# Recurrent block with 64 experts: transposes of the sorted segments moved, SyncE's pairs unrolled, coefficient stores on ScalarE's queue

## The diff under test

- The schedule of transposes is a table by unit (`TURN_AT`, `TURN_0`). Segment 0's coef and x move into the last three units of the first pass; the second y transpose of a segment, which stood behind the segment's last double, moves into the next segment's first double. TensorE does a turn right after a unit's gate and up, ahead of a down product; ScalarE right after the unit's silu; VectorE at the start of a unit, ahead of the product and the weight splits.
- ScalarE's queue stores a segment's coefficients right behind its copy out of PSUM; SyncE did so before, at fixed places in its order. There is one semaphore per segment.
- `order` holds one expert per element: two value loads in place of one load, a modulo and a division.
- SyncE's doubles 0 to 3 of a segment are straight code under nested conditions (0 and 1 before), and only later ones run in the loop. Two coefficient loads of the first pass are issued behind the first gate and up load of a segment's pair.
- The low parts of expert pairs 3 and 4 are made by GpSimd in segment 1 (by VectorE in segment 0 before).

The diff, cut to its core ("..." marks what is left out):

```diff
+        TURN_AT = ({0: ("coef", 1), 1: ("x", 1, 0), 2: ("coef", 2), 3: ("x", 1, 1)},
+                   {0: ("x", 2, 0), 1: ("coef", 3), 2: ("x", 2, 1), 3: ("y", 0, 0)},
+                   {0: ("x", 3, 0), 1: ("y", 0, 1), 2: ("x", 3, 1), 3: ("y", 1, 0)},
+                   {0: ("y", 1, 1), 3: ("y", 2, 0)},
+                   {0: ("y", 2, 1), 2: ("y", 3, 0), 3: ("y", 3, 1)})
...
+        TURN_0 = {N1 - 3: ("coef", 0), N1 - 2: ("x", 0, 0), N1 - 1: ("x", 0, 1)}
...
             def experts(k):
-                both = sp.value_load(order[0:1, k:k + 1], min_val=0, max_val=NE * NE - 1)
-                return [sp.snap(both % NE, min_val=0, max_val=NE - 1), sp.snap(both // NE, min_val=0, max_val=NE - 1)]
+                return [sp.value_load(order[0:1, PAIR * k + m:PAIR * k + m + 1], min_val=0, max_val=NE - 1)
+                        for m in range(PAIR)]
...
-            for a in range(5, n_uses_1):
+            for a in range(5, n_uses_1 - 2):
                 coefs_of_use(a)
...
             load_gate_up(third, 0)
+            for a in range(n_uses_1 - 2, n_uses_1):
+                coefs_of_use(a)
             sp.wait_ge(rows_out, 16 * NT)
...
-            store_coefs(0)
             load_row_coefs(2)
-            sp.wait_ge(coef_s_out, 32)
+            sp.wait_ge(coef_s_out[0], 32)
             load_s_coefs(0, 0, 0)
             load_s_coefs(0, 1, 1)
-            store_coefs(1)
+            load_rows(2)
             load_row_coefs(3)
-            load_rows(2)
...
-                if s + 1 < NS and s > 0:
-                    store_coefs(s + 1)
...
-                with sp.If(doubles[s] > 1):
-                    double(1, sp.snap(n0 + 4, min_val=N1 + 4, max_val=N1 + 4 * 80))
-                    later_doubles(sp, n0, doubles[s], lambda n, i: double(i, n), 2)
+                def nested(i):
+                    with sp.If(doubles[s] > i):
+                        double(i, sp.snap(n0 + 4 * i, min_val=N1 + 4, max_val=N1 + 4 * 80))
+                        if i < 3:
+                            nested(i + 1)
+                        else:
+                            later_doubles(sp, n0, doubles[s], lambda n, i: double(i, n), 4)
+                nested(1)
...
             def copy_segment_coefs(s):
...
                 act.activation(coef_s[s % 2][:, :], misc, ACT.Copy).then_inc(coef_s_ready, 1)
+                act.wait_ge(coef_s_ready, s + 1)
+                for a in range(2):
+                    act.dma_start(rank_by_tile[:, s, :, a, :],
+                                  coef_s[s % 2][a * NE:(a + 1) * NE, :].rearrange("r (i p) -> r i p", p=P)
+                                  ).then_inc(coef_s_out[s], 16)
...
             def double(n, s, extra, opens=False):          # VectorE
                 for u in range(4):
+                    extra(u)
...
                         low_gate_up(n + (u - 1), u // 2)
-                    extra(u)
...
             def segment(s):                                # VectorE
...
                 double(first[s], s, extra, True)
-                if s == 0:
-                    low_a(3, 0)
-                    low_a(4, 1)
                 later_doubles(dve, first[s], doubles[s], lambda n, i: double(n, s, lambda u: None))
-                if s > 0:
-                    turned_sums(s - 1, 1)
```

More of the change, by code:

```diff
@@ L207, in recurrent_block_kernel @@
         place = sb("place", [P, 2 * NE])
-        order = sb("order", [1, 2 * NPAIR], I32)
+        order = sb("order", [1, 3 * NPAIR], I32)
         level = sb("level", [P, NT])
@@ L240, in recurrent_block_kernel @@
         res = [cb_s[i // 2][:, i % 2 * BLK:(i % 2 + 1) * BLK] for i in range(4)]
+        rank_by_tile = rank_dram[0:NE].rearrange("r (s i a p) -> r s i a p", s=NS, a=2, p=P)
         ident = cst[:, C_IDENT:C_IDENT + P]
@@ L329, in recurrent_block_kernel @@
         coef_s_ready = sem("coef_s_ready")
-        coef_s_out = sem("coef_s_out")
+        coef_s_out = [sem(f"coef_s_out{s}") for s in range(NS)]
         xs_h_ready = sem("xs_h_ready")
@@ L426, in not_pool @@
             return BEHIND + 2 * sum(o < s for o in SHARING) + (min(u, 2) if s in SHARING else 0)
[L429 to L434, removed]
-            if s > 0:
-                turns += [("y", s - 1, 0), ("y", s - 1, 1)]
-        turns += [("y", NS - 1, 0), ("y", NS - 1, 1)]
+        TURN_AT = ({0: ("coef", 1), 1: ("x", 1, 0), 2: ("coef", 2), 3: ("x", 1, 1)},
[4 rows of a table added]
+        turns = [("coef", 0), ("x", 0, 0), ("x", 0, 1)] + [what for at in TURN_AT for what in at.values()]
         AT_UNIT = {12: ("add", 0), 13: ("add", 1), 14: ("back", 0), 15: ("back", 1)}
@@ L566, in _ @@
             load_a_weights(4, chosen[4])
-            for a in range(5, n_uses_1):
+            for a in range(5, n_uses_1 - 2):
                 coefs_of_use(a)
-            rank_by_tile = rank_dram[0:NE].rearrange("r (s i a p) -> r s i a p", s=NS, a=2, p=P)
+            sp.wait_ge(depth_ready, 1)
+            first, doubles = segments(sp)
             def load_rows(s):
@@ L583, in load_row_coefs @@
                              ).then_inc(xr_coef_in[s % 2], 16)
[L585 to L593, removed]
             def experts_at(k):
-                at = sp.snap(k, min_val=PA, max_val=NPAIR)
-                both = sp.value_load(order[0:1, bass.ds(at, 1)], min_val=0, max_val=NE * NE - 1)
-                return [sp.snap(both % NE, min_val=0, max_val=NE - 1), sp.snap(both // NE, min_val=0, max_val=NE - 1)]
+                return [sp.value_load(order[0:1, bass.ds(k * PAIR + m, 1)], min_val=0, max_val=NE - 1)
+                        for m in range(PAIR)]
             def pair_behind(s, i):
@@ L651, in double @@
                     if isinstance(i, int) and i == 0:
-                        sp.wait_ge(coef_s_out, 32 * (s + 1))
+                        sp.wait_ge(coef_s_out[s], 32)
                     use(j, i, n)
@@ L698, in store @@
                 sp.dma_start(out_rows[:, block_columns(k)], res[k % 4]).then_inc(res_out[k % 4], 16)
-            for p in range(3, min(8, N2 // 2)):
+            for p in range(3, N2 // 2 - 1):
                 later_b_coefs(p)
@@ L705, in _ @@
                 sp.dma_start(moe_back[:, block_columns(k)], moe_rows[:, block_columns(k)]).then_inc(moe_in[k // 2], 16)
[L706 to L709, removed]
+                if k == 1:
+                    later_b_coefs(N2 // 2 - 1)
             for k in range(NB):
@@ L968, in totals, with turn_at @@
                   .then_inc(totals_ready, 1)
+            def turn_at(what):
+                kind, *of = what
+                if kind == "coef":
+                    turn_segment_coefs(*of)
+                elif kind == "x":
+                    turn_segment(*of)
+                elif kind == "y":
+                    turn_sorted_sums(*of)
+                elif kind == "add":
+                    turn_moe(*of)
+                else:
+                    turn_back(*of)
             whole = (xh, xl)
@@ L985, in _ @@
                     totals()
+                if n in TURN_0:
+                    turn_at(TURN_0[n])
                 if n >= LAG:
@@ L988, in _ @@
                     down(n - LAG, set_of(op)[1], (n - LAG) % 4, ob, o if op is None else None)
[L989 to L992, removed]
             pe.wait_ge(depth_ready, 1)
             first, doubles = segments(pe)
-            turn_segment(0, 1)
-            turn_segment_coefs(1)
             def double(n, s, before, extra, begins=None):
@@ L1006, in double @@
                 gate_up(n, GU[0], moving, at[0], 0)
+                extra(0)
                 down(n - 3, before[0], 1, 1)
-                extra(0)
                 if begins is not None:
@@ L1011, in double @@
                 gate_up(n + 1, GU[0], moving, at[1], 1)
+                extra(1)
                 if before is RING:
@@ L1014, in double @@
                 down(n - 2, before[1], 2, 0)
-                extra(1)
                 pe.wait_ge(gu_l_ready, n - (N1 - 4))
                 gate_up(n + 2, GU[1], moving, at[0], 2)
+                extra(2)
                 down(n - 1, before[2], 3, 1)
-                extra(2)
                 gate_up(n + 3, GU[1], moving, at[1], 3)
+                extra(3)
                 pe.wait_ge(wd_l_ready, n - (N1 - 2))
@@ L1025, in double @@
                     pe.matmul(y_bank(1), zero_w[:, :], xs_h[s % 2][:, at[0]], start=True, stop=True)
-                extra(3)
             RING = (WD[0], WD[1], WD[1])
@@ L1031, in later @@
                 double(n, s, RING, lambda u: None)
[L1033 to L1037, removed]
             def segment(s):
                 def extra(u):
[L1041 to L1046, removed]
+                    if u in TURN_AT[s]:
+                        turn_at(TURN_AT[s][u])
                 last_of_first = tuple(set_of(p)[1] for _, _, p in first_units[-LAG:])
@@ L1050, in segment @@
                 later_doubles(pe, first[s], doubles[s], lambda n, i: later(n, s))
-                if s > 0:
```

(51 more changed lines are left out.)

## The program it belongs to

```python
xn = layernorm(x)                                  # 4096 tokens x 128
s = attn_ref(xn, ...)                              # spectral filter, 24-bit code, decoder
topk_idx, topk_w = route(xn, router_w, e_bias)     # 8 of 64 experts, from 4 of 8 groups
coef = zeros((T, 64)).at[arange(T)[:, None], topk_idx].add(topk_w)
g = einsum('th,ehi->tei', xn, Wg)                  # Wg, Wu: 64 x 128 x 64
u = einsum('th,ehi->tei', xn, Wu)
moe = einsum('tei,eih->th', silu(g) * u * coef[:, :, None], Wd)
shared = silu(xn @ SWg) * (xn @ SWu) @ SWd
out = x + s * silu(moe + shared)
```

## The kernel as it stood

| what | value |
|---|---|
| time, median of 3 runs | 364.62 us (364.48 to 366.72) |
| the profiled execution: time, span | 364.94 us, 363.1 us |
| TensorE matmul busy | 285.6 us (79%) |
| VectorE busy | 276.3 us (76%) |
| ScalarE busy | 186.0 us (51%) |
| GpSimd busy | 181.5 us (50%) |
| DMA, mean over the span | 127 GB/s |
| chain that ended last, by engine | PE 32%, DVE 26%, issue 13%, DMA 9%, POOL 8%, SPq 7%, ACT 2% |

### Profiler output for the unedited kernel

The page is one execution under the profiler, slowest core; times in us unless marked ns, Lnnn a source line. Parts: engine busy times, 40 slices in busy tenths (PEclk is TensorE's granted clock), DMA queues, the critical chain, the costliest instruction groups (busy, mean ns, idle before and its releaser), DMA issues.

```text
span 363.1 us, 5794 instructions
## 1 busy us (share of the span) xinstructions
PE 285.6 (79%) x1252; PEld 226.4 (62%) x1253; DVE 276.3 (76%) x694; ACT 186.0 (51%) x371; POOL 181.5 (50%) x182
## 2 busy tenths in 40 slices
PE   0485937929778999997888398969898997998872
PEld 0384935617656888885666286647676775886751
DVE  5999999992799897966378375857586866887783
ACT  1556362823425656655577064636466663655431
POOL 2145539400136777714244238563855555776643
PEclk9966555987988999999899889998999998999997
DMA  7300000113353964673844534449545440357314
GB/s 246 116 0 2 1 1 0 26 33 60 97 151 109 261 185 140 194 195 89 239 164 120 168 96 145 144 134 255 185 156 159 158 161 29 107 171 226 122 65 168
DMA packets 40341, 46.09 MB, mean 127 GB/s; under 512 B 12016, under 2 KB 30448, under 8 KB 40304
## 3 DMA queue, kind: packets, MB, share of 16 engines
q1 hardware_dynamic: 37744, 40.39, 37.9%
q0 software_dynamic: 2560, 5.31, 4.7%
HBM read 36.14 MB, written 9.54 MB: 126 GB/s over the span
## 4 chain that ended last, share of the span: by engine, by line
PE 32%; DVE 26%; issue 13%; DMA 9%; POOL 8%; SPq 7%; ACT 2%; POOLq 1%; DVEq 0%; ACTq 0%
PE gu_ps L721 7%; PE gu_ps L723 6%; PE gu_ps L722 6%; POOL sgc_all L1833 5%; DMA sfc<-coef_by_rank_sorted 4%; PE y_ps L721 3%; PE y_ps L722 3%; PE y_ps L723 3%; DMA raw_gu<-in_wgu 2%; SPq L518 2%; DVE work L1498 2%; POOL moe_rows L1867 2%; SPq L523 2%; ACT sg_all L1227 2%; DMA xc<-moe_rows 1%
## 5 line engine op out<-in xcount | busy, mean ns | idle before, releaser
L1537 DVE TENSOR_TENSOR y_ps<-y_ps,sgc_all 128x512 f32<-128x512 f32 x84 | 58.6, 698 | 44.1 <-POOL sgc_all L1833 39.3
L1227 ACT ACTIVATE sg_all<-gu_ps 128x512 f32<-128x512 f32 x92 | 54.9, 597 | 51.6 <-PE gu_ps L723 43.3
L1833 POOL TENSOR_TENSOR sgc_all<-sg_all,sfc 128x512 f32<-128x512 f32 x40 | 52.1, 1308 | 53.4 <-ACT sg_all L1227 38.0
L1233 ACT ACTIVATE hh_all<-y_ps 128x512 fp32r<-128x512 f32 x92 | 55.0, 597 | 33.4 <-DVE y_ps L1537 31.7
L1545 DVE TENSOR_TENSOR hl_all<-y_ps,hh_all 128x512 fp32r<-128x512 f32 x92 | 62.6, 680 | 0.0
L1867 POOL DMA_INDIRECT moe_rows<-xc,ids x32 | 32.1, 1003 | 18.4 <-issue 11.0
L1852 POOL DMA_INDIRECT rows_sorted<-xc,pos x32 | 32.6, 1019 | 9.6 <-issue 9.6
L721 PE MATMUL gu_ps<-xs_h,gu_l 128*128 128x512 f32 x44 | 20.3, 460 | 8.4 <-ACT sg_all L1227 7.6
L1833 POOL TENSOR_TENSOR sgc_all<-sg_all,cb_a 128x512 f32<-128x512 f32 x14 | 18.1, 1290 | 17.1 <-ACT sg_all L1227 15.4
L1541 DVE TENSOR_TENSOR sgc_all<-sg_all,cb_a 128x512 f32<-128x512 f32 x26 | 17.9, 688 | 4.0 <-ACT sg_all L1227 3.4
L1826 POOL TENSOR_TENSOR wa_l<-raw_a,wa_h 128x384 fp32r<-128x384 f32 x3 | 3.8, 1279 | 33.5 <-ACT wa_h L1209 33.5
(11 more groups left out here) (290 smaller groups left out, 799.8 us busy)
## 6 DMA issues: line engine op xcount, KB each, us to landing
sfc<-coef_by_rank_sorted SPq DMA_DIRECT2D x22, 512.0 KB, 4.1
cb_a<-coef_by_expert SPq DMA_DIRECT2D x40, 256.0 KB, 3.9
raw_gu<-in_wgu SPq DMA_DIRECT2D x48, 64.0 KB
xc<-rows_sorted SPq DMA_DIRECT2D x4, 528.0 KB, 6.0
x_sb<-in_x SPq DMA_DIRECT2D x8, 256.0 KB, 5.0
xc<-moe_rows SPq DMA_DIRECT2D x8, 256.0 KB, 5.3
out_y<-sfc SPq DMA_DIRECT2D x8, 256.0 KB, 2.0
raw_wd<-in_wd SPq DMA_DIRECT2D x44, 32.0 KB
```

The costliest lines, as they stand in the source:

```text
L1227: act.activation(sg[b], g_bank, ACT.Silu).then_inc(silu_ready, 1)
L1233: act.activation(hh[q], u_bank(q), ACT.Copy).then_inc(hh_ready, 1)
L1537: dve.tensor_tensor(u_bank(q), u_bank(q), by, ALU.mult).then_inc(h_ready, 1)
L1833: pool.tensor_tensor(sgc[b], sg[b], cb[:, b * BLK:(b + 1) * BLK], ALU.mult).then_inc(sgc_ready, 1)
```

## On the chip

New time over old: 1.0119, so slower.

| | before | changed |
|---|---|---|
| median of 20 runs, us | 364.39 (360.43 to 370.37) | 364.98 (362.51 to 370.24) |
| ratio, with its 95% interval | 1 | 1.0119 (1.0083 to 1.0154) |
| profiled execution: time, span, us | 364.94, 363.1 | 363.02, 361.1 |

The change made the kernel 1.2% slower; 8 us less had been forecast.

What follows compares the result with a forecast made beforehand. It took segments' openings, between about 165 and 300 us, as limited by waits between engines, not TensorE's work. Gains of 4 + 3 + 4 less costs of 2 and 1 gave 8 us off 364.6: 356 us, range 346 to 364.

Steps and rivals of the forecast that it cites:

- the one term that was set to zero: SyncE's expert lookup: two value loads against one load with modulo and division were taken as even, 0 us.
- The pace of 9.15 us per double: Late in segment 3 a double takes 9.15 us (261.81 to 270.96), taken as the pace without waits between engines.
- Longer straight code with jumps over it: On SyncE, straight code jumped over at short segments was estimated to cost 0 to 2 us; 1 us charged.
- Segment 2's opening double: Most of GpSimd's 6.7 us wait for VectorE's copy goes; 17.05 us becomes 12 to 13 us, 4 us counted.
- Segment 0's start: Transposition moves two units earlier and the coefficient store no longer queues on SyncE, so the load comes earlier: 3 us gained.
- SyncE's saved loop entries: Segments 1 to 3: two loop entries fewer, with six fewer store issues and earlier second y transposes, gain 4 us together.
- ScalarE's stores: ScalarE takes over four pairs of store issues, 5.3 us in all, ahead of units' high parts; 2 us charged.

## Review

### Why the prediction was wrong

The prediction was 356 us, 8 us less than before; the change measured 1.2% slower. The step that failed is the one term that was set to zero: that two value loads against one load with modulo and division are even. They are not, and this is the main cause of the outcome. With the old lookup put back alone the changed kernel took 359.18 us in place of 368.54 us beside it; with the new lookup alone the kernel before took 374.75 us in place of 363.94 us. So the lookup costs 9.4 to 10.8 us, and the rest of the change gives 4.8 us (359.18 against 363.94) where 8 us had been forecast.

- *The pace of 9.15 us per double was taken as the undisturbed one.* It was SyncE's own: the chain of waits from 261 to 272 us of the kernel before holds SyncE's issues and lookups and one product on GpSimd, and no TensorE. A value load with its address and what follows takes SyncE 0.6 us, the modulo or division that it replaced some 0.05 us, and a double has two lookups. The loop's double went to 10.24 us with the new lookup alone, to 10.81 us in the changed kernel, and came back to 9.14 us with the old lookup. Most of the other 0.57 us of the changed kernel's loop is two gaps of SyncE, 0.36 us in the second lookup (at 279.71) and 0.28 us at the loop's end (at 284.55), where the kernel before with the new lookup has 0.03 and 0.13 us; what makes them is open. In the kernel before the loop runs five doubles, so its pace explains 5.5 us of the lookup's price there; the two profiled executions differ by 7.4 us (370.5 against 363.1), the medians by 10.8 us, and the difference is not traced to a place.
- *Longer straight code with jumps over it, charged 1 us.* Undersized, together with the new lookup. In the changed kernel SyncE stands 4.21 us behind the jump at the end of segment 1 and 2.88 us behind the one at the end of segment 2 (4.96 and 2.99 us in a repeat of the same kernel, called the repeat below), in no wait that the profile shows. With the old lookup the first is 0.42 us and the second is not in the chain. So 6.1 of the 10.4 us by which the repeat's profiled execution is longer than that with the old lookup are lost between the opening loads of segments 1 and 3 (51.34 against 45.25 us), and the loop's slower pace is the smaller part there. Not all of the first gap is lost: with the old lookup SyncE stands 1.58 us a little later, at 191.50. That the gaps are the fetch of code was only argued.
- *Segment 2's opening double: 4 us forecast.* The wait went as forecast: GpSimd's 6.7 us behind VectorE's copy is gone, while with the new lookup alone, and the copy at its old place, it is still 7.0 us. The gain is smaller than it looks: 17.05 to 12.74 us compares kernels with different lookups. With the old lookup in both the double went from 17.05 to 14.13 us, with the new one in both from 15.16 to 12.89 us in the repeat, so 2.3 to 2.9 us.
- *Segment 0's start: 3 us forecast.* Its load came 4.1 us earlier. (The store was issued at 165.22 in place of 170.01; TensorE's transposition moved by one unit and ahead of that unit's down product, not by the two units named, and ScalarE's copy moved from behind the first pass into the same unit.) But half is given back at once: segment 0's double went from 8.65 to 10.88 us. The second of segment 1's stores, issued at 173.88 us, took 6.08 us to land in the profiled execution, and segment 1's load waited for it to 180.07 us:

```profile
173.24 0.60 ACTq L1238
173.88 6.08 DMA coef_by_rank_sorted<-xc
180.07 3.75 DMA sfc<-coef_by_rank_sorted
```

  The landing is not the only limit there: with the stores back on SyncE they took 2.5 us, and the load still came only at 181.56.

- *SyncE's saved loop entries, in a term of 4 us.* Not seen: with the old lookup and the old loop the kernel took 359.93 us, with the old lookup and the unrolling 358.87 us in the same series, and the last double's opening load came at 279.08 us against 278.94. With the unrolling SyncE waits longer for GpSimd's weights instead; its waits over the whole span, both with the old lookup, first unrolled, then with the old loop (in total, times, longest):

```profile
SPq L526 <- POOL sgc_all L1827: 11.4, 7, 4.7
...
SPq L526 <- POOL sgc_all L1821: 6.4, 5, 2.8
```

- *A gain that the prediction does not name.* In the kernel before SyncE stored segment 2's coefficients only from 191.67 us, behind its work for segment 1's double, and segment 2's opening load waited 4.8 us for them to land:

```profile
SPq L645 <- DMA coef_by_rank_sorted<-coef_s: 4.8, 1, 4.8
```

  In the changed kernel ScalarE stores them from 179.14 us and each lands 2.5 us after its issue. With the old lookup the stretch from segment 1's opening load to segment 2's went from 16.31 to 10.06 us, the largest gain of all these stretches. With the new lookup the gap of 4.21 us stands at the same place and takes most of it back (15.41 us in the repeat).
- *ScalarE's stores, charged 2 us.* No cost is seen: with the stores back on SyncE the time was 368.22 us against 368.54 us. But this does not price them. Back on SyncE, the stores for segment 2 were issued at 191.72 and 192.46 us and took 4.1 to 4.7 us to land, so the load had to wait for them just where the gap behind the jump stands otherwise. The same swap with the old lookup, without the gap, was not run.

So the terms other than the lookup did not come out one by one either. In the profiled execution with the old lookup segment 3's opening load comes 13.0 us earlier than before (224.61 against 237.56), but the span is only 7.5 us shorter (355.6 against 363.1): 5.5 us are given back in segment 3 and behind it, and no run shows by what. That the 7.5 us lie close to the 8 us forecast is luck.

The two parts nearly add up: 10.8 us for the lookup alone less 4.8 us for the rest alone is 6.0 us, and the whole change measured 4.6 us (368.54 against 363.94).

### What to carry to other kernels

Before a change adds instructions to a queue engine, look at the chain of waits in the steady stretch: where it holds nothing but that engine's issues and lookups, an instruction added there is time (1.1 us per double for two value loads here), even though the page lists no busy time for that engine. On SyncE a load of a register from memory (0.6 us with what belongs to it) was no fair trade for register arithmetic (0.05 us); pack values into one word and unpack them with arithmetic. Look also behind jumps over code that is not run, where the changed kernel stood 2.9 to 5.0 us. A wait that goes is not a gain of its whole length: GpSimd's wait of 6.7 us went, and its double became 2.3 to 2.9 us shorter. And a swap that shows no difference can have another limit at the same place, as the stores had; make it again once that limit is gone.

### What the runs showed of the hardware

- A value load with a computed address on SyncE shows as three pieces, about 0.05, 0.28 and 0.17 us, with 0.03 to 0.04 us between them; with a modulo or division by 64 the piece ahead of an issue was 0.09 to 0.10 us in place of 0.04 to 0.05 us.
- The gap behind the same forward jump was 4.21 us in one kernel (4.96 us in its repeat) and 0.42 us in another that differs in the lookup alone. The kernel with the stores on SyncE has 4.14 us there, but the load behind it had to wait for a store as well, so it says nothing about the jump. One transfer on the DMA queue for instructions falls within the gap in both executions (near 193 us); the view does not say for which engine. The Trainium skill, "Runtime: NRT & Kernel Launch", section on instruction fetch mechanics, says that a taken branch whose target lies outside the small window of code at hand has to wait for a fetch of the target's page. The gap of 4.21 us with a transfer of instructions in it fits that rule, but with the new lookup no run varied the length of the code by itself; with the old one, segment 2's opening load came at 189.42 us with the straight code and at 189.35 with the loop.
- The stores on ScalarE's queue took it 0.60 to 0.98 us each to issue (median 0.67), SyncE's 0.62 to 0.70 us in the kernel before. Stores of the same size took from 2.5 us (segment 2's, on ScalarE) to 6.08 us (the second of segment 1's) to land in one execution.
